# Fetching 38 of 3125 gather tiles row by row on SyncE, and waits without an increment of their own

### What does this kernel compute?

```python
h = relu(layernorm(x))
# relational convolution, twice: type of an edge = argmax of 10 attributes
sums = segment_sum(h[src], dst * 10 + edge_type, N * 10)
mean = sums / max(count, 1)
h1   = einsum('nrd,rdo->no', mean, w_rel) + h @ root + bias
x = x + (the two convolutions)

# attention
h = relu(layernorm(x)); xl = h @ W_l; xr = h @ W_r      # (N, 4, 32)
e = leaky_relu(xr[dst] + xl[src]); score = einsum('ehc,hc->eh', e, att)
alpha = segment_softmax(score, dst)
x = x + segment_sum(alpha * xl[src], dst) + bias
```

### What does the change do?

In every sixteenth group, from group 24 on (38 groups: 24, 40, ..., 616), GpSimd gathers four tiles in place of five. SyncE fetches the 128 rows of the fifth by 128 transfers of one row (528 bytes) each, eight per group over sixteen groups, into a tile of its own; when the slot is free it copies this tile there. The row numbers are read into registers sixteen at a time, in every second group. The wait for a group's gathers counts one less where a tile is missing, and waits for the copy. Besides, `gate` no longer increments a semaphore, in all passes and on all engines.

```diff
+TURN = 16
+TAKE = P // TURN
+BYROW = [TURN * n + TURN + 8 for n in range((GROUPS - TURN - 9) // TURN + 1)]
...
+def gathered(g, slots):
+
+    return 16 * sum(G - 1 if h in BYROW else G for h in range(g % slots, g + 1, slots))
...
-    passed = {}
-
-    def gate(eng, name, *waits):
-
-        if name not in passed:
-            passed[name] = sem(f"gate_{name}")
+    def gate(eng, *waits):
+
         for s, v in waits:
             eng.wait_ge(s, v)
-        eng.sem_inc(passed[name])
...
+    class RowByRow:
+
+
+        def __init__(self, name, eng, kind, table, rows, which):
+            self.eng, self.kind, self.table, self.rows, self.which = eng, kind, table, rows, which
+            self.s_which = [sem(f"{name}_which_in{k}") for k in range(2)]
+            self.s_rows = [sem(f"{name}_rows_in{k}") for k in range(4)]
+            self.values, self.s_put = None, sem(f"{name}_rows_put")
+
+        def numbers(self, n):
+
+            at = (BYROW[n] * G + G - 1) * P
+            self.eng.dma_start(self.which[n % 2], src.rearrange("(a e) -> a e", a=1)[:, at:at + P]).then_inc(self.s_which[n % 2], 16)
+
+        def take(self, g):
+
+            n, part = g // TURN, g % TURN
+            if n >= len(BYROW):
+                return
+            if part == 0:
+                self.eng.wait_ge(self.s_which[n % 2], 16 * (n // 2 + 1))
+            if part % 2 == 0:
+                self.values = load(self.eng, self.kind, self.which[n % 2], TAKE * part, 2 * TAKE, N - 1)
+            for m in range(TAKE):
+                p = TAKE * part + m
+                self.eng.dma_start(self.rows[n % 2][p:p + 1, :], self.table[ds(self.values[p % (2 * TAKE)], 1), 0:self.rows[0].shape[1]]).then_inc(self.s_rows[n % 4], 16)
+            if part == 1 and n + 1 < len(BYROW):
+                self.numbers(n + 1)
+
+        def put(self, g, to):
+
+            n = BYROW.index(g)
+            self.eng.wait_ge(self.s_rows[n % 4], 16 * P * (n // 4 + 1))
+            self.eng.dma_start(to, self.rows[n % 2]).then_inc(self.s_put, 16)
+
+        def whole(self, g):
+
+            if g in BYROW:
+                self.eng.wait_ge(self.s_put, 16 * (BYROW.index(g) + 1))
...
-                                gate(pool, "pool", (s_i[k], 16 * (i + 1)))
+                                gate(pool, (s_i[k], 16 * (i + 1)))
                                 if not peel:
-                                    gate(pool, "pool", (s_free, SLOTS * (i - 1) + k + 1))
-                                for q in range(G):
+                                    gate(pool, (s_free, SLOTS * (i - 1) + k + 1))
+                                for q in range(G - 1 if SLOTS * i + k in BYROW else G):
...
+                        fetch = RowByRow("a_f", sp, SP_, xlw, apart, which)
+                        fetch.numbers(0)
...
-                                gate(sp, "sp", (s_g[k], 16 * G * (i + 1)))
+                                sp.wait_ge(s_g[k], gathered(g, SLOTS))
+                                fetch.whole(g)
                                 sp.sem_inc(s_here, 1)
...
+                                if g + SLOTS - 1 in BYROW:
+                                    fetch.put(g + SLOTS - 1, gbuf[before][:, (G - 1) * W:])
+                                fetch.take(g)
```

More of the change, by code:

```diff
@@ L232, in part @@
                 if step == 0:
-                    gate(dve, "dve", (self.s_ea[h], 32 * n + 32))
+                    gate(dve, (self.s_ea[h], 32 * n + 32))
                 if not isinstance(before, int) or before > 0:
-                    gate(dve, "dve", (self.s_op, before))
+                    gate(dve, (self.s_op, before))
                 if step == 0:
@@ L251, in turn @@
             def turn(self, pe, n):
-                gate(pe, "pe", (self.s_op, 10 * n + 10))
+                gate(pe, (self.s_op, 10 * n + 10))
                 if not isinstance(n, int) or n > 0:
-                    gate(pe, "pe", (self.s_key, n))
+                    gate(pe, (self.s_key, n))
                 nc.tensor.transpose(self.pk[:, 0:CH], self.rel[:, :], ident[0:CH, 0:CH]).then_inc(self.s_turned, 1)
             def key(self, dve, n, c):
-                gate(dve, "dve", (self.s_turned, n + 1))
+                gate(dve, (self.s_turned, n + 1))
                 nc.vector.scalar_tensor_tensor(key_f[:, ds(c * CH, CH)], dst_f[:, ds(c * CH, CH)], float(NREL), self.pk[:, 0:CH],
@@ L650, in group @@
                         def group(g, k):
-                            gate(pool, "pool", (s_free, g + 1))
+                            gate(pool, (s_free, g + 1))
                             for q in range(G):
@@ L668, in release @@
                         def release(m, k, upto):
-                            gate(act, "act", (s_pe, count_q(upto)))
+                            gate(act, (s_pe, count_q(upto)))
                             a.activation(stage[k][:, :], src_i[:, ds(G * m + G * QSLOTS, G)], ACT.Copy).then_inc(s_free, 1)
@@ L677, in groups @@
                             for k in range(n):
-                                gate(act, "act", (s_g[k], 16 * G * (i + 1)))
+                                gate(act, (s_g[k], 16 * G * (i + 1)))
                                 act.sem_inc(s_here, 1)
@@ L699, in read @@
                             if k == 0 and later:
-                                gate(sp, "sp", (s_t, 3 * n - 3))
+                                gate(sp, (s_t, 3 * n - 3))
                             if k == 0 and first:
@@ L722, in body @@
                                 if chunk and k == 6 and not (isinstance(j, int) and j + 3 >= CT):
-                                    gate(sp, "sp", (rels.s_used, 2 * j + c + 1))
+                                    gate(sp, (rels.s_used, 2 * j + c + 1))
                                     rels.fetch(sp, j + 3, c)
@@ L764, in mean @@
                             if here and k == 2:
-                                gate(dve, "dve", (s_sr[odd], 16 * parts * half + 16 * parts))
+                                gate(dve, (s_sr[odd], 16 * parts * half + 16 * parts))
                                 v.tensor_scalar(inv[:, :], S3[:, :, D], 1.0, None, ALU.max).then_inc(s_c, 1)
@@ L812, in body @@
                                     if not peel:
-                                        gate(dve, "dve", (s_st[k], 16 * i))
+                                        gate(dve, (s_st[k], 16 * i))
                                     v.scalar_tensor_tensor(acc[k][:, :], acc[(k - 1) % ALOOK][:, :], cont[0:KW, ds(s, 1)], pg[bank(c, k)],
@@ L851, in mean @@
                                 if not isinstance(n, int) or n >= 1:
-                                    gate(pe, "pe", (s_cpy, 3 * n), (s_add, n))
+                                    gate(pe, (s_cpy, 3 * n), (s_add, n))
                                 turn(odd, range(0, 4), pT[0])
@@ L930, in dve @@
                     if later:
-                        gate(dve, "dve", (self.s_out[odd], 16 * half))
-                        gate(dve, "dve", (self.s_t, n - 1))
+                        gate(dve, (self.s_out[odd], 16 * half))
+                        gate(dve, (self.s_t, n - 1))
                     elif n == 0:
@@ L942, in dve @@
                 if here and k == 3:
-                    gate(dve, "dve", (self.s_x[odd], 16 * half + 16))
+                    gate(dve, (self.s_x[odd], 16 * half + 16))
                     dve.wait_ge(self.s_m, n + 1)
@@ L953, in pe @@
                     if after:
-                        gate(pe, "pe", (self.s_ht, n), (self.s_y, n))
+                        gate(pe, (self.s_ht, n), (self.s_y, n))
                     t.transpose(self.ptr, self.hn[odd][:, 0:D], ident[0:TN, 0:TN]).then_inc(self.s_t, 1)
@@ L971, in sync @@
                     if later:
-                        gate(sp, "sp", (self.s_y, n - 1))
+                        gate(sp, (self.s_y, n - 1))
                     rows = XROWS if isinstance(n, int) and n == QT - 1 else TN
@@ L976, in sync @@
                 if here and k == 7:
-                    gate(sp, "sp", (self.s_hn, n + 1))
+                    gate(sp, (self.s_hn, n + 1))
                     sp.dma_start(htab[1][ds(n * TN, TN), :], self.hn[odd][:, :]).then_inc(self.s_out[odd], 16)
@@ L1043, in one @@
                     if made < ROOT:
-                        gate(dve, "dve", (self.s_root, ROOT * n + made))
+                        gate(dve, (self.s_root, ROOT * n + made))
                 if part == 0:
@@ L1060, in dve @@
                 if here and k == 5:
-                    gate(dve, "dve", (self.s_add, n + 1))
+                    gate(dve, (self.s_add, n + 1))
                     v.bn_stats(self.stat[:, :], to).then_inc(self.s_st, 1)
                 if here and k == 6:
-                    gate(dve, "dve", (self.s_st, n + 1))
+                    gate(dve, (self.s_st, n + 1))
                     v.bn_aggr(self.mv[:, :], self.stat[:, :]).then_inc(self.s_var, 1)
@@ L1073, in dve @@
                 if here and k == 1:
```

(18 more changed lines are left out.)

### Where does the old version spend its time?

The page is one execution under the profiler, slowest core; times in us unless marked ns, Lnnn a source line. Parts: engine busy times, 40 slices in busy tenths (PEclk is TensorE's granted clock), DMA queues, the critical chain, the costliest instruction groups (busy, mean ns, idle before and its releaser), DMA issues. The chain is left out here.

```text
span 12295.6 us, 236908 instructions
## 1 busy us (share of the span) xinstructions
PE 8900.2 (72%) x59600; PEld 8118.6 (66%) x59600; DVE 7756.9 (63%) x17430; ACT 2045.8 (17%) x5895; POOL 9013.9 (73%) x9486
## 2 busy tenths in 40 slices
PE   2666667877777766666777777767777777777777
PEld 2666667777777666666777777755666666666666
DVE  4555456666666555545777777755666676766767
ACT  1000000000000000000000000014444444444442
POOL 2777777777777577777777777757777777777776
PEclk6877889999999888888889889988989999999998
DMA  5666455555555444445555555557888888888887
GB/s 131 138 137 138 86 94 116 116 116 116 116 116 117 92 82 82 82 82 95 116 116 117 116 117 117 117 122 201 236 236 235 233 236 233 236 234 233 238 235 205
DMA packets 1439046, 1838.34 MB, mean 150 GB/s; under 512 B 371751, under 2 KB 1003264, under 8 KB 1431525
## 3 DMA queue, kind: packets, MB, share of 16 engines
q0 software_dynamic: 300000, 634.20, 29.6%
q1 hardware_dynamic: 915809, 888.29, 27.0%
q10 hardware_dynamic: 221967, 300.69, 8.0%
HBM read 1361.75 MB, written 458.67 MB: 148 GB/s over the span
## 5 line engine op out<-in xcount | busy, mean ns | idle before, releaser
L653 POOL DMA_INDIRECT p_g<-htab,p_i x6250 | 5928.7, 949 | 1972.6 <-issue 1886.4
L883 PE MATMUL p_pg<-p_g,p_oh 128*120 x33600 | 4830.8, 308 | 1784.6 <-ACTq L679 1441.2
L883 PEld LDWEIGHTS p_pg<-p_g,p_oh 128*120 128x120 f32 x33600 | 4570.7, 213 | 2011.7 <-issue 1981.3
L1257 POOL DMA_INDIRECT a_g<-xlw,a_i x3125 | 2992.9, 958 | 1037.0 <-issue 874.8
L755 DVE SCALAR_TENSOR_TENSOR p_oh<-key,qbase,p_cols 128x600 f32<-128x600 f32 x3370 | 2803.4, 832 | 12.8 <-issue 12.7
L814 DVE SCALAR_TENSOR_TENSOR p_acc<-p_acc,cont,p_pg 120x129 f32<-120x129 f32 x3360 | 1168.1, 348 | 2596.9 <-PE p_pg L883 2332.2
L670 ACT ACTIVATE p_i<-src_i 128x5 int32<-128x5 int32 x1240 | 258.4, 208 | 7581.3 <-DMA p_g<-htab,p_i 6804.6
L1730 PE MATMUL a_px<-a_g,ident 128*128 x1450 | 741.2, 597 | 850.8 <-SPq L1312 793.5
L1719 PE MATMUL a_pg<-a_v,a_into 128*128 128x132 f32 x7000 | 963.0, 287 | 59.8 <-POOL a_v L1276 23.4
L1719 PEld LDWEIGHTS a_pg<-a_v,a_into 128*128 128x128 f32 x7000 | 897.0, 200 | 71.0 <-issue 29.4
L1730 PEld LDWEIGHTS a_px<-a_g,ident 128*128 128x128 f32 x1450 | 242.2, 209 | 930.4 <-issue 929.7
(11 more groups left out here) (231 smaller groups left out, 6848.6 us busy)
## 6 DMA issues: line engine op xcount, KB each, us to landing
a_xj<-xjw ACTq DMA_DIRECT2D x725, 330.0 KB
xjw<-a_g SPq DMA_DIRECT2D x625, 330.0 KB
partial<-p_acc SPq DMA_DIRECT2D x3360, 60.5 KB
a_dst<-in_dst_dram SPq DMA_DIRECT2D x625, 320.0 KB
p_s<-partial SPq DMA_DIRECT2D x2100, 60.5 KB
p_g<-htab,p_i POOLq DMA_INDIRECT x6250
a_g<-xlw,a_i POOLq DMA_INDIRECT x3125
a_xr<-xrw ACTq DMA_DIRECT2D x728, 66.0 KB
```

The costliest lines, as they stand in the source:

```text
L653: pool.indirect_dma_start(gath[:, (k * G + q) * W:(k * G + q + 1) * W], None, table, bass.IndirectOffsetOnAxis(ap=stage[k][:, q:q + 1], ax ...
L883: last = t.matmul(pg[bank(c, k)], onehot[b][:, q * KW:(q + 1) * KW], gath[:, ds(to + q * W, W1)], start=(q == 0), stop=(q == G - 1))
L1257: pool.indirect_dma_start(gbuf[k][:, q * W:(q + 1) * W], None, xlw, bass.IndirectOffsetOnAxis(ap=stage[k][:, q:q + 1], axis=0)).then_inc(s ...
```

### What were the times without the change?

| | before |
|---|---|
| median of three runs | 12296.69 us |
| profiled execution: time | 12297.42 us |
| profiled execution: span | 12295.6 us |
| granted TensorE clock, mean | 0.873 |
| TensorE (PE) busy | 8900.2 us, 72% |
| VectorE (DVE) busy | 7756.9 us, 63% |
| ScalarE (ACT) busy | 2045.8 us, 17% |
| GpSimd (POOL) busy | 9013.9 us, 73% |
| DMA packets | 1439046, 1838.34 MB |

### Did it help?

The edit cost 1.2% of the run time.

The kernel became slower. With the change the median was 12456.14 us (12429.74 to 12460.68, six runs) against 12298.76 us for the kernel before on the same chip: a ratio of 1.0125, with a 95% interval of 1.0112 to 1.0138.

What follows compares the result with a forecast made beforehand. The prediction took GpSimd's indirect gathers to bound all three passes. From 12297 us it subtracted 48 for gathers and 1 for increments and added 3 for late landings: 12251 us, range 12236 to 12330 us.

Steps and rivals of the forecast that it cites:

- 38 gathers less give 48 us: Attention pass, GpSimd: 38 of 3125 gathers removed at 1.26 us each save 48 us of the engine setting the pace.
- The end moves with the gathers: Attention pass: all other work follows the gathers, so the kernel's end should move with the 48 us saved on GpSimd.
- SyncE's new work fits below 6.31 us, and what it lags is taken up by the free slots: Attention pass, SyncE: 5.2 to 5.6 us plus perhaps half a microsecond stays below 6.31 us; slots absorb some groups' lag.
- The strongest way to the other side: In attention, SyncE at 6.7 us a group paces 608 groups: 243 us more, about 12540 us; chance of slower 0.21.
- The increment behind each gate (the helper that waits ahead of an operation) gives 1 us: All passes: removal counts nothing on GpSimd; elsewhere it falls into idle time except stretches without gathers; 1 us gain summed.
- 4864 small transfers make the others land late, 3 us: DMA engines, at 0.85, get 4864 more small transfers; late landings take back 3 us of the gain.

### Why was the prediction wrong?

The main cause of the measured outcome is the instruction time of SyncE. It runs its loop in order, once for each group of gathers, and the change put eight one-row transfers into it, each with its address from a register. With their register instructions they take 3.45 us, reading sixteen row numbers into registers takes 1.25 us in every second group, and SyncE's own time (in which it waits for nothing that the profile names) rose from 2.0 to 6.2 us per group. With 0.44 us of waits on top it needs 6.62 us, where GpSimd issues a group in 6.31 us; so slots come free too late, the median time went from 12298.76 to 12456.14 us (1.0125), and GpSimd stood idle 205 us longer in the attention pass while it worked 46 us less. Three kernels show that it is the instruction time. With all transfers kept, but with fixed addresses and no reads of row numbers (own time 4.5 us), the kernel was faster than before, at 0.9947 of its time. With no transfer at all, but the rows replaced by satisfied waits of 3.9 us in a group (own time 6.1 us), it was slower, at 1.0039; with waits of 1.9 us it was at 0.9943. With four rows in a group in place of eight (19 tiles) it was faster than before, at 0.9967.

**38 gathers less give 48 us.** Borne out, as far as the runs can tell. With the gathers left out and neither transfers nor a late SyncE the kernel took 0.9943 of the time before (interval 0.9926 to 0.9959), some 70 us less; taking out the increment behind the waits, on the kernel before, gave 21 us less (0.9981), which leaves about 50 us, with some 20 us of uncertainty on it. In the change GpSimd was spared the same 38 gathers (46 us less work), but it no longer set the pace, so that this could not show in the time.

**The end moves with the gathers.** It did, but the gathers no longer moved with GpSimd. Their pace went from 6.31 to 6.62 us a group, and the rest of the kernel followed: from the start of the last gather to the end it was 170 us before and after.

**SyncE's new work fits below 6.31 us, and what it lags is taken up by the free slots.** This is the step that failed. The prediction took 1.57 us for SyncE's old work, 3.6 to 4.0 us for eight rows and perhaps half a microsecond for the register read in every second group, at most 6.1 us. The rows were priced a little too high (3.45 us). The old work was priced too low: 1.57 us runs from the store to the last fetch of one group and leaves out the semaphore instructions ahead of the store and the reading of the slot counts, 1.07 us in every fifth group before; over the whole pass it is 2.0 us. The read of row numbers took 1.25 us in the mean, more than twice the guess. The Trainium skill, page "DMA: Bandwidth & Descriptors", section "Latency and other measured facts", gives a floor of about 600 ns for one `tensor_load`. SyncE's reads here mostly lie well above it, at a median of 1.17 us for sixteen row numbers and 1.07 us (before) or 1.33 us (after) for five slot counts. They do not agree with it as a floor: some reads of the five counts took 0.52 us before, the read of a single one 0.29 us, and the measurement decides. All this together comes to 6.1 to 6.2 us, which would still have fitted. What weighed most is that the prediction compared SyncE's instruction time with GpSimd's pace as if it could be filled to the brim. 0.4 us of waits in the same loop, for the destinations to land and for TensorE, stay even when SyncE is late: it was 0.4 us in each of the three kernels in which SyncE was late, also in the one without transfers. The sum to compare was 6.62 us, and not the own time alone. Most of it is the wait for the destinations: their fetch is issued just ahead of the eight rows and is waited for right behind the next store, some 4.3 us later in a group without a register read, and it took 4.9 us to land (median). Slots give a start, not a pace: five slots can hide a delay of some groups once, and nothing over 608 groups.

**The strongest way to the other side** (SyncE needs more time for a group than GpSimd) was named with the mechanism that the runs show, at 6.7 us a group and about 12540 us; the prediction gave slower by over 0.2% a chance of 0.21. At the measured 6.62 us it gives 608 x 0.31 = 188 us more, against 157 us measured; taking off the 21 us that the increments turned out to be worth gives 167.

**The increment behind each gate (the helper that waits ahead of an operation) gives 1 us.** The size was wrong: with the increments alone taken out the kernel took 21 us less (0.9981, interval 0.9972 to 0.999). GpSimd's spacing of 1.25 us between gathers did not change, as forecast. The largest single part lies between the passes: from the start of the last gather of the second pass to that of the first of the third it was 85.1 us before (8095.6 to 8180.7) and 71.6 us with the increments alone taken out (8080.2 to 8151.8), and GpSimd's longest wait between the first two passes fell from 65.8 to 60.9 us. These two traces are from different chips and differ by 32 us in all, so the parts are no exact shares of the 21 us; but two kernels on one chip, both with 38 tiles by row, show the same: 85.9 us between the passes with the increments and 74.7 us without them (there with fixed rows). Dependent operations of the layer norm on VectorE start 0.19 us apart in this stretch in place of 0.31 us. Some 80 of them lie in it, an estimate of up to 80 x 0.12 = 10 us; this share was not measured by itself. With the row fetch and the increments together the kernel took 1.0162 in place of 1.0125 of the time, more than these 21 us (0.0019); from first to last gather its attention pass took 4133 us against 4114. The increment in each turn of the late SyncE's loop would explain that (its pace was 6.65 against 6.62 us a group), but it was not tested alone.

**4864 small transfers make the others land late, 3 us.** Nothing landed later: from issue to landing the last gather of a group took 4.78 us before and with the change, the fetch of the destinations 4.98 and 4.90 us (medians). With all transfers at fixed addresses (0.9947) and with none (0.9943) the kernel took the same time within the scatter, which is too wide to tell 0 from the 3 us.

### What carries over to other kernels?

Before work is handed to an engine that only issues DMAs, add up all its instructions in one turn of its loop, register reads and rare ones included, and the waits of the loop that would remain if it were late; the sum has to stay clearly below the pace of the engine that it is to help, as here 4.5 us in 6.3 did, and 6.1 and 6.2 did not. Compare the prices on both sides: a tile by row costs SyncE 128 x 0.41 = 52 us to save GpSimd 1.26 us, so the helping engine's idle time is soon used up: SyncE had 4.3 us of it in a group, in which four rows fitted and eight, with their register reads and the waits that stay, did not. A sharp test of "instruction time or traffic" is a pair of kernels, one with the traffic at constant addresses, one with satisfied waits in its place; the length of those waits has to be read from the trace, as they were half as long here as meant at first.

### What did the runs show of the hardware?

The time for which a DMA holds SyncE hardly follows its size: 0.23 us for a row of 528 bytes and 0.34 to 0.38 us for the store of 330 KB. From row to row it is 0.41 us with the registers, and 0.30 us with constant addresses. The Trainium skill, page "DMA: Bandwidth & Descriptors", section "Issuing engines are not separate DMA queues", says that DMAs from several engines run on the same sixteen DMA engines, and that issuing from several saves only the issuing engine's time, usually small beside the transfer. The rows delayed no other DMA here (4.98 and 4.90 us to landing for the fetch of the destinations, before and with the change), but for transfers as small as these the issuing engine's time, 0.41 us a row with the registers, is what set the pace: at eight rows a group the kernel was slower (1.0125), at four faster (0.9967).

On SyncE an instruction with two waits and nothing to wait for comes every 60 ns (3.9 us for 64 of them in a group, in the kernel with sixteen waits for a row). An increment on an instruction of its own costs 0.12 us in a chain of dependent VectorE operations (0.31 against 0.19 us from start to start), though the operations themselves last 0.15 us in both.
